# One-core hybrid kernel: the stretch up to the first scan rewritten

## What was changed

The two filling steps are taken out of the loop and written out by hand, for each engine. Batch 0 goes through the front in halves of two token tiles and through the mid stage in halves of 128 features; its delta is stored in two halves, and the first four `ddb` loads wait for the first alone. Softplus of batch 0 has its ReLU and its "1 + exp" on VectorE instead of ScalarE. Batch 1 is read into `x_back`; its scaling and its sum run on VectorE instead of GpSimd, between pieces of batch 0. The scan's input of unit 0 is made on VectorE (`first_bx`), the state's constants too. The dummy products of `stay_warm` go from 8, 2 and 18 to 7, 1 and 9. The large weights are requested ahead of batch 2's input. The core of the diff:

```diff
@@ -354,12 +357,13 @@
 
         def sp_first(e):
             x_tile = lambda b: t_in["x"][b].rearrange("(t p) d -> p t d", p=P)
+            e.dma_start(x_front, x_tile(0)).then_inc(x_in[0], 16)
             e.dma_start(vec, t_in["vec"]).then_inc(w_small, 16)
-            e.dma_start(x_front, x_tile(0)).then_inc(x_in[0], 16)
             e.dma_start(ident, t_in["ident"]).then_inc(w_small, 16)
             e.dma_start(sel, t_in["sel"]).then_inc(w_small, 16)
             e.dma_start(rows, t_in["rows"].partition_broadcast(P)).then_inc(w_small, 16)
             e.dma_start(w_in, kn(t_in["w_in"])).then_inc(w_mamba, 16)
+            e.dma_start(x_back, x_tile(1)).then_inc(x_in[1], 16)
             e.dma_start(w_xp, kn(t_in["w_xp"])).then_inc(w_mamba, 16)
             e.dma_start(w_dt[0:RANK, :], t_in["w_dt"]).then_inc(w_mamba, 16)
...
                 n = NJ * b + j
-                e.wait_ge(dd_sent, 16 * (b + 1))
+                if b == 0 and j < 4:
+                    e.wait_ge(dd_half, 16)
+                else:
+                    e.wait_ge(dd_sent, 16 * (b + 1))
...
 
-            for i in range(-2, NB + 2):
+            def first_batches():
+
+                e.wait_ge(xh_ok, 1)
+                e.dma_start(rows_of(xh_dram[0]), x_front).then_inc(xh_sent[0], 16)
+                more_weights()
+                e.wait_ge(xh_sent[0], 16)
+                e.dma_start(x_front, x_tile(2)).then_inc(x_in[0], 16)
+                ring_out(e, "xp", 0, 0)
+                e.dma_start(bc_dram[0], dbc[RANK:NR, :]).then_inc(bc_sent[0], 16)
+                bc_load(0, 0)
+                bc_load(0, 1)
+                e.wait_ge(xh_ok, 2)
+                e.dma_start(rows_of(xh_dram[1]), x_back).then_inc(xh_sent[1], 16)
+                dd_first = dd_dram[0].rearrange("(f p) c t -> p f c t", p=P)
+                e.wait_ge(du_half, 1)
+                e.dma_start(dd_first[:, 0], dd_out[:, 0]).then_inc(dd_half, 16)
+                e.wait_ge(du_ok, 1)
+                e.dma_start(dd_first[:, 1], dd_out[:, 1]).then_inc(dd_sent, 16)
+                for j in range(4):
+                    dd_load(0, j)
...
                     e.wait_ge(xn_ok, b)
-                moments(x_front, f_stats, f_mv).then_inc(f_var, 1)
-
-            def first_front():
-
-                e.wait_ge(h_raw, 1)
-                own.up(e.tensor_tensor(tok(T0), tok(T0), over_tiles(row("ln1_g")), ALU.mult))
+                moments(x_back if b == 1 else x_front, f_stats, f_mv).then_inc(f_var, 1)
+
+            def first_scale(k):
+
+                half = tok(T0)[:, 2 * k:2 * k + 2, :]
+                of_two = lambda r: r.unsqueeze(1).to_broadcast([P, 2, D])
+                e.wait_ge(h_raw if k else raw_half, 1)
+                own.up(e.tensor_tensor(half, half, of_two(row("ln1_g")), ALU.mult))
                 e.wait_ge(own.sem, own.n)
-                e.tensor_tensor(tok(T0), tok(T0), over_tiles(row("ln1_b")), ALU.add).then_inc(h_ok, 1)
-                e.wait_ge(h_ok, 1)
-                e.wait_ge(xn_ok, 1)
-                e.tensor_tensor(x_front, x_front, tok(T0), ALU.add).then_inc(xh_ok, 1)
+                e.tensor_tensor(half, half, of_two(row("ln1_b")), ALU.add).then_inc(h_ok if k else h_half, 1)
+
+            def first_sum(b):
+                e.wait_ge(h_ok, b + 1)
+                e.wait_ge(xn_ok, b + 1)
+                x = x_back if b == 1 else x_front
+                e.tensor_tensor(x, x, tok(T0), ALU.add).then_inc(xh_ok, 1)
+
+            def first_xc(f):
+                e.wait_ge(tanh_ok if f else tanh_half, 1)
+                e.wait_ge(conv_ok, f + 1)
+                e.scalar_tensor_tensor(xc[0][:, f, :], dd_out[:, f, 0, :], 1.0, feat(mid0)[:, f, :], ALU.add, ALU.mult).then_inc(xc_ok if f else xc_half, 1)
+
+            def first_relu(f):
+                ring_out(e, "dt", 0, f)
+                e.tensor_scalar(feat(mid1)[:, f, :], ring("dt", 0, f), col("dt_b", f), 0.0, ALU.add, ALU.max).then_inc(relu_ok, 1)
+
+            def first_one(f):
+                e.wait_ge(exp_first, f + 1)
+                e.wait_ge(sz_ok, 1)
+                e.tensor_scalar(dd_out[:, f, 1, :], feat(mid0)[:, f, :], 1.0, None, ALU.add).then_inc(one_ok, 1)
+
+            def first_lost(f):
+
+                e.wait_ge(one_ok, f + 1)
+                e.scalar_tensor_tensor(feat(mid0)[:, f, :], dd_out[:, f, 1, :], 1.0, feat(mid0)[:, f, :], ALU.subtract, ALU.subtract).then_inc(part_ok, 1)
+                e.wait_ge(part_ok, f + 1)
+                e.wait_ge(relu_ok, f + 1)
+                own.up(e.tensor_tensor(feat(mid1)[:, f, :], feat(mid1)[:, f, :], feat(mid0)[:, f, :], ALU.subtract))
+
+            def first_delta(f):
+                ln, w_ = dd_out[:, f, 0, :], dd_out[:, f, 1, :]
+                e.wait_ge(own.sem, own.n)
+                e.wait_ge(soft_ok if f else soft_half, 1)
+                ins = e.tensor_tensor(ln, ln, feat(mid1)[:, f, :], ALU.add)
+                if f == 0:
+                    own.up(ins)
+                    e.wait_ge(own.sem, own.n)
+                else:
+                    ins.then_inc(d_ok, 1)
+                    e.wait_ge(d_ok, 1)
+                e.tensor_tensor(w_, ln, xc[0][:, f, :], ALU.mult).then_inc(du_ok if f else du_half, 1)
+
+            def first_bx():
+
+                e.wait_ge(dd_in[0], 16)
+                e.wait_ge(bc_in[0], 32)
+                e.tensor_tensor(hb[0], ddb[0][:, 1:2, :].to_broadcast([P, 2, L]), bcb[0][:, 0, :, :], ALU.mult).then_inc(bx_first, 1)
 
             def norm_moments(src, which, var):
...
-            first_front()
-            for i in range(-1, NB + 2):
+            for k in range(2):
+                first_scale(k)
+            first_sum(0)
+            e.wait_ge(exp_A, 1)
+            e.tensor_scalar(A_neg, A_neg, -1.0, None, ALU.mult).then_inc(set_A, 1)
+            front_moments(1)
+            e.wait_ge(set_bias, 2)
+            for f in range(NF):
+                e.wait_ge(c_init, 1)
+                e.tensor_scalar(c_state[:, f, :], c_state[:, f, :], in_c2[:, f:f + 1], None, ALU.add).then_inc(c_init, 1)
+            for f in range(NF):
+                conv(0, f)
+            for f in range(NF):
+                first_xc(f)
+            e.wait_ge(h_raw, 2)
+            own.up(e.tensor_tensor(tok(T0), tok(T0), over_tiles(row("ln1_g")), ALU.mult))
+            mid_sz(0)
+            e.wait_ge(own.sem, own.n)
+            e.tensor_tensor(tok(T0), tok(T0), over_tiles(row("ln1_b")), ALU.add).then_inc(h_ok, 1)
+            for f in range(NF):
+                first_relu(f)
+            first_one(0)
+            first_one(1)
+            first_lost(0)
+            first_lost(1)
+            for f in range(NF):
+                first_delta(f)
+            first_sum(1)
+            e.wait_ge(w_gate, 64)
+            e.tensor_scalar(uh, uh, 0.5, None, ALU.mult).then_inc(set_gate, 1)
+            e.tensor_scalar(uo, uo, 0.5, None, ALU.mult).then_inc(set_gate, 1)
+            first_bx()
+            for i in range(NB + 2):
...
-            e.activation(A_neg, vec[:, c2:c2 + NJ * SG], ACT.Exp).then_inc(exp_A, 1)
+            def first_tiles(k, dst, which, done):
+
+                for t in (2 * k, 2 * k + 1):
+                    ins = e.activation(dst[:, t, :], x_front[:, t, :], ACT.Identity, scale=f_rs[:, which, t:t + 1], bias=f_nb[:, which, t:t + 1])
+                if done is not None:
+                    ins.then_inc(done, 1)
+
+            def first_square(k):
+                e.wait_ge(h_ok if k else h_half, 1)
+                for t in (2 * k, 2 * k + 1):
+                    ins = e.activation(tok(T1)[:, t, :], tok(T0)[:, t, :], ACT.Square, accum_out=f_sq[:, t:t + 1])
+                if k:
+                    ins.then_inc(sq_ok, 1)
+
+            def first_rms():
+                e.wait_ge(f_rstd, 2)
+                for t in range(NT):
+                    ins = e.activation(tok(mid0)[:, t, :], tok(T0)[:, t, :], ACT.Copy, scale=f_sq[:, t:t + 1])
+                ins.then_inc(m_ok, 1)
+
+            def first_th(f):
+                e.wait_ge(conv_ok, f + 1)
+                e.activation(dd_out[:, f, 0, :], feat(mid0)[:, f, :], ACT.Tanh).then_inc(tanh_ok if f else tanh_half, 1)
+
+            def first_exp(f):
+                ring_done(e, "dt", 0, f)
+                e.activation(feat(mid0)[:, f, :], ring("dt", 0, f), ACT.Abs, bias=col("dt_b", f)).then_inc(r_act, 1)
+                ring_out(e, "dt", 0, f)
+                e.activation(feat(mid0)[:, f, :], feat(mid0)[:, f, :], ACT.Exp, scale=-1.0).then_inc(exp_first, 1)
+
+            def first_ln(f):
+                e.wait_ge(one_ok, f + 1)
+                e.wait_ge(xc_ok, 1)
+                e.activation(dd_out[:, f, 0, :], dd_out[:, f, 1, :], ACT.Ln).then_inc(soft_ok if f else soft_half, 1)
 
...
-            for i in range(-2, NB + 2):
+            e.wait_ge(f_rstd, 1)
+            first_tiles(0, tok(T0), 1, raw_half)
+            first_tiles(1, tok(T0), 1, h_raw)
+            first_square(0)
+            first_square(1)
```

(134 more changed lines are left out.)

## The program it belongs to

```python
x0 = layernorm_plain(x)                       # input norm, no weights
h  = layernorm_plain(x0) * ln1_g + ln1_b
m  = h * rsqrt(mean(h*h) + eps) * rms_w
xi, z = split(m @ in_proj_w)
xc = silu(causal_conv4(xi) + conv_b)
dbc = xc @ x_proj_w                           # 64 for delta, 16 B, 16 C
delta = softplus(dbc[:, :64] @ dt_proj_w + dt_proj_b)
h_t = exp(delta * A) * h_{t-1} + (delta * xc) * B   # the scan, 256 x 16 states
y = sum_n h_t * C + D * xc ;  y = y * silu(z)
```

## Baseline

| | |
|---|---|
| time, median of 3 | 1632.35 us |
| time of the profiled execution | 1629.72 us |
| span of the profiled execution | 1627.9 us |
| PE busy | 1398.9 us (86%) |
| DVE busy | 1181.1 us (73%) |
| ACT busy | 884.7 us (54%) |
| POOL busy | 684.1 us (42%) |
| chain that ended last, by engine | PE 62%, DVE 20%, issue 10%, ACT 4%, POOL 2% |

### Profiler output for the unedited kernel

One profiled execution on the slowest core, in us unless ns is written; L12 is line 12 of the kernel. 1 busy time (PEld: TensorE's weight loads), 2 busy tenths in 40 slices (PEclk: granted clock), 3 DMA queues, 4 the chain that ended last, 5 costly groups with the idle time before them and its releaser, 6 DMA issues.

```text
span 1627.9 us, 17393 instructions
## 1 busy us (share of the span) xinstructions
PE 1398.9 (86%) x5576; PEld 671.8 (41%) x5576; DVE 1181.1 (73%) x1836; ACT 884.7 (54%) x1513; POOL 684.1 (42%) x400
## 2 busy tenths in 40 slices
PE   6534889999999998999957999999999999989994
PEld 2202344545353545465432333434444443434442
DVE  3698898989898998860168777676868677666225
ACT  5564858585857664622212565546565655555533
POOL 2577878787879777621314122212130212100000
PEclk9866899999999999999976999999999999999997
DMA  6515161606161515100255333333232432320044
GB/s 199 174 42 192 40 221 39 222 28 221 40 207 54 193 54 181 52 26 17 62 136 117 72 80 81 91 69 77 55 91 67 92 79 50 83 53 15 15 156 142
DMA packets 93787, 158.05 MB, mean 97 GB/s; under 512 B 8592, under 2 KB 74704, under 8 KB 90576
## 3 DMA queue, kind: packets, MB, share of 16 engines
q1 hardware_dynamic: 93696, 156.94, 33.5%
HBM read 110.91 MB, written 46.01 MB: 96 GB/s over the span
## 4 chain that ended last, share of the span: by engine, by line
PE 62%; DVE 20%; issue 10%; ACT 4%; POOL 2%; DMA 2%; SPq 0%; DVEq 0%; POOLq 0%; ACTq 0%
PE psum L990 24%; PE psum L1945 8%; PE psum L1879 7%; PE psum L1853 7%; PE psum L1824 6%; PE psum L1868 5%; DVE psum L543 5%; DVE mx L1347 4%; PE psum L1035 2%; DVE middle L505 2%; DVE hb L543 1%; DVE hb L546 1%; PE psum L1819 1%; DVE stats L1323 1%; DVE bg_stats L473 1%
## 5 line engine op out<-in xcount | busy, mean ns | idle before, releaser
L1347 DVE TENSOR_REDUCE mx<-psum 128x1 f32<-128x512 f32 x512 | 344.5, 686 | 186.1 <-PE psum L1853 183.0
L1604 ACT ACTIVATE pw<-psum 128x512 f32<-128x512 f32 x512 | 301.7, 598 | 301.7 <-PE psum L1868 299.0
L920 POOL TENSOR_TENSOR hb<-ddb,bcb 128x1024 f32<-128x1024 f32 x128 | 309.7, 2442 | 65.5 <-DVE middle L505 51.6
L543 DVE TENSOR_TENSOR_SCAN psum<-psum,hb 128x512 f32<-128x512 f32 x224 | 261.5, 1213 | 29.6 <-ACT psum L736 18.1
L1853 PE MATMUL psum<-kp,qp 96*128 96x512 bf16 x512 | 208.6, 409 | 37.7 <-DVE mx L1347 27.8
L736 ACT ACTIVATE psum<-ddb,A_neg 128x512 f32<-128x512 f32 x256 | 165.3, 681 | 79.7 <-DVE hb L546 60.2
L1868 PE MATMUL psum<-qp,kp 99*128 99x512 bf16 x512 | 199.0, 390 | 8.2 <-ACT pw L1604 6.5
L1762 POOL TENSOR_TENSOR rstd<-rstd,neg_half 128x4 f32<-128x4 f32 x16 | 16.3, 1018 | 446.5 <-DVE rstd L1332 446.5
L546 DVE TENSOR_TENSOR hb<-psum,bcb 128x1024 f32<-128x1024 f32 x112 | 137.2, 1225 | 3.9
L1879 PE MATMUL psum<-pw,v_sb 128*32 128x512 f32 x1024 | 134.7, 647 | 0.5 <-ACT pw L1604 0.5
L990 PE MATMUL psum<-back,w 128*128 128x512 f32 x256 | 115.3, 605 | 8.3 <-ACT back L752 8.3
(11 more groups left out here) (200 smaller groups left out, 2203.7 us busy)
## 6 DMA issues: line engine op xcount, KB each, us to landing
ddb<-dd SPq DMA_DIRECT2D x64, 512.0 KB, 6.1
bcb<-bc SPq DMA_DIRECT2D x32, 512.0 KB, 6.5
parts<-parts_sb SPq DMA_DIRECT2D x96, 128.0 KB
dd<-dd_out SPq DMA_DIRECT2D x8, 1024.0 KB, 4.8
qp<-parts SPq DMA_DIRECT2D x32, 256.0 KB, 8.0
kp<-parts SPq DMA_DIRECT2D x16, 384.0 KB, 4.5
x_front<-x_dram SPq DMA_DIRECT2D x8, 512.0 KB, 4.0
xh<-x_front SPq DMA_DIRECT2D x8, 512.0 KB, 4.5
```

Source lines behind the costliest of these rows:

```text
L543: e.tensor_tensor_scan(to[:, g, :], a[:, g, :], h[:, g, :], 0.0, ALU.mult, ALU.add).then_inc(scan_ok, 1)
L920: e.tensor_tensor(hb[n % NHB], ddb[k % NSLOT][:, 1:2, :].to_broadcast([P, 2, L]), bcb[q][:, 0, :, :], ALU.mult).then_inc(bx_ok, 1)
L1347: used.up(e.tensor_reduce(mx[u % 2][:, n:n + 1], bank(used.n % 2), AXIS.X, ALU.max))
L1604: e.activation(pw[n % NPW], bank(5 + n % 2), ACT.Exp, scale=HD ** -0.5).then_inc(exp_ok, 1)
```

## Forecast, written ahead of the run

It took a chain of short dependent steps to bound the kernel up to the first scan, VectorE from there on. The first scan would start 9.6 us earlier; 9.5 kept from 1632.35 us gave 1623 us, range 1617 to 1630.

## On the chip

Change in run time: -0.45%.

The change took the median from 1630.49 us (6 runs, 1628.58 to 1634.82) to 1623.15 us (6 runs, 1619.3 to 1624.61). The ratio is 0.9955 with a 95% interval of 0.9943 to 0.9967: 7.3 us less, between 5.4 and 9.3. That is inside the range, and just short of the gain of over 0.5% that the prediction gave as likeliest. The 1632.35 us from which the prediction set out are the median of the first three runs of before; with three more it is 1630.49.

What follows compares the result with a forecast made beforehand.

Steps and rivals of the forecast that it cites:

- the gain of over 0.5%: Whole kernel: faster by over 0.5%, chance 0.62; within 0.5% had 0.33, slower by over 0.5% 0.05.
- Whatever starts the first scan earlier moves all that follows by the same amount: From the first scan on: VectorE's work there is unchanged, so an earlier start moves everything behind it equally; 9.5 us kept.
- The terms up to delta: Ahead of the first scan: four shortenings bring delta complete near 42.1 us and its store out near 43.8, 8.0 earlier.
- The norm in halves: Ahead of delta: norm in halves, without waiting for the residual sum, saves about 2 us, estimated from 0.6 us half operations.
- The overlap of convolution, `xc` and its product: Ahead of delta: overlapping the convolution, xc and its product saves 1.5 us.
- The softplus in halves on two engines: Ahead of delta's store: softplus computed in halves on two engines saves about 2.2 us.
- The 4.0 us of contention: Delta's last two VectorE operations take up to 3.25 us each while GpSimd scales batch 1, 1.23 alone: 4.0 us.
- SyncE waits for batch 1's sum, so the half store gives nothing.: At delta's store: SyncE first waits for and stores batch 1's sum, so storing delta in halves gains nothing.
- From there 7.7 us pass, then 1.2 on VectorE instead of 2.3: From delta's store: 7.7 us to unit 0's input near 51.8, then 1.2 us on VectorE; first scan near 53.2.
- ScalarE should be ready near 50 and not bind.: Ahead of the first scan: ScalarE, after batch 1's transposed copy and a 1.28 us table load, is ready near 50.
- The way to the other side, TensorE's clock.: At 180 to 240 us: with 17 dummy products instead of 28 the clock could stay low, ending near 1639 us.

## Looking back

### Why the prediction was right in the time and wrong in some of its steps

The main cause of the measured 7.3 us is that the first scan starts 8.05 us earlier (62.85 to 54.80 us) and most of that reaches the end: the last scan starts 7.08 us earlier. Over the kernel before, the kernel after and six variants, first scans between 49.92 and 62.85 us go with medians between 1618.9 and 1630.5, 0.89 us of time for each us of start between the two ends. Steps of about 1 us are not resolved: first scans at 53.59 and 54.80 gave 1623.5 and 1623.15.

**"Whatever starts the first scan earlier moves all that follows by the same amount."** Right in the main. Putting batch 0's softplus back alone started the scan 3.06 us later and cost 4.2 us; requesting the feed-forward weights later, with delta's stores ahead of batch 1's, started it 4.88 us earlier than in the kernel after and gained 4.2. The amount is somewhat less than the same: between the two ends 12.93 us of first scan left 10.57 us at the last one.

**The terms up to delta.** Right in sum: delta's second half was said to be complete near 42.1 us and is at 42.3, the store's issue was said to be 43.8 and is 43.90. The norm in halves was said to give 2 us; TensorE's first transposition starts at 17.60 instead of 19.62 in the traces. Of these 2.02 us, 0.50 come from a term that the prediction did not have: the input is now requested ahead of the vector of small weights, and its first statistics start at 4.73 instead of 5.23. The overlap of convolution, `xc` and its product was said to give 1.5 us; from the first transposition to the first product with `xc` pass 11.49 us instead of 12.44, 0.95 less. Neither of the two was undone alone. The softplus in halves on two engines was said to give 2.2 us; undone alone it is worth 3.06 us of first scan. The 4.0 us of contention were real: the two last operations of delta took 3.26 and 3.25 us while GpSimd scaled batch 1, and are now four halves of 0.69 each; with batch 1's scaling back on GpSimd the two halves that ran beside it took 2.84 and 2.71. The Trainium skill, SBUF — State Buffer, section "Who interferes with whom", says that a VectorE instruction with two inputs in SBUF contends with a GpSimd instruction that reads SBUF; these durations agree.

**"SyncE waits for batch 1's sum, so the half store gives nothing."** The wait was there, but it was not the main reason. With delta's stores ahead of batch 1's, the first half store left at 41.03 instead of 43.90 us, and the first load of it could be issued only at 47.66 instead of 48.89; the first scan came 1.2 us earlier and the time stayed at 1623.5. What held it back was the DMA traffic. In the four variants with delta's stores first and the weights where they were, the half store left at 39.78 to 41.03 us, and its first load at 47.55 to 49.25, not the sooner for an earlier store. The changed kernel asks for its bytes in less time: between 44 and 48 us the engines move 405 GB/s at a share of 1.05, where before they had been idle for 4 us ahead of the store. The small store of B and C takes 5.2 us behind the weights (before 1.7), so the 2 MB of `bcb` loads leave at 36.9 us, and delta's store stands behind them. With delta's stores first and 2 MB of feed-forward weights requested later, the store of B and C took 1.7 us again, delta's store 2.9, the scan started at 49.92 and the kernel took 1618.94 us. Not all of what stands ahead is weights: batch 2's input (512 KB) is now requested at 25.84 us instead of 66.65 and lands 10.9 us later, near 36.7, just ahead of the store of B and C; it was not moved alone. The Trainium skill, DMA: Bandwidth & Descriptors, section "Queues, rings and completion order", says that each DMA engine consumes its queue in order; the order of these landings agrees.

**"From there 7.7 us pass, then 1.2 on VectorE instead of 2.3", first scan at 53.2.** This step failed in size: the scan started at 54.80, 1.6 us later. From delta's store to the arrival of its data passed 8.77 us instead of 7.7: the figure of before was read from a stretch with idle DMA engines and carried over to one with full ones. The 1.2 us on VectorE were 1.23. Behind them the scan waited 0.90 us for ScalarE, where the forecast leaves 0.2. The sum itself has a slip the other way: 43.8 and 7.7 make 51.5 and not 51.8, so by its own terms the first scan was due near 52.9.

**"ScalarE should be ready near 50 and not bind."** Wrong, by less than a microsecond. It was done with batch 1's copy at 48.0 us, sooner than forecast, but its table load of 1.28 us did not start then; it started at 52.71, when the data had come, and the decay behind it released the scan. One exponential of a single element placed ahead of the wait loaded the table at 47.98 and cut the time from data to scan from 2.13 to 1.26 us. The Trainium skill, ScalarE: Activation LUTs, section "What ACT_TABLE_LOAD costs", gives 1283 ns for the load itself, and the trace agrees. The section adds about 1380 ns of drain for every switch of tables; here the decay began 1.30 us after the load's start (52.71 to 54.01), so the 2.66 us that it gives in all did not show.

**A path the prediction did not see.** It priced the way from before to after along delta's store alone. In the kernel before, the chain of waits ran through batch 1's norm, on GpSimd and ScalarE, until 60.7 us; delta's data had come at 59.5. Delta's gain could count because the change also took GpSimd out of batch 1's path: with batch 1's scaling and sum put back on GpSimd, behind the softplus, the data was there at 51.2 us and the scan still began at 56.82, 2.95 later than with them on VectorE. The move of batch 1's norm passes into idle time was worth nothing while delta's data came near 51.7 us (first scan 53.87 with them behind the softplus, 53.59 with them ahead; 1622.05 against 1623.5 us). With the norm behind the softplus ScalarE was done with batch 1 only at 51.4 us, so where the data is there at 47.8, as with the weights requested later, that place should cost up to 3.6 us. This is an estimate from these two times and was not run.

**The way to the other side, TensorE's clock.** It did not come: the granted clock was 0.90 against 0.91 in 180 to 240 us and 0.83 in both kernels over 63 to 320 us. Ahead of the first scan it did fall, to 0.50 in 44 to 48 us where it had been 1.00 in the same stretch, but the transposition of batch 1, which runs there, took 1.94 us and before, in 56 to 60 us at 0.70, 1.97. That the fewer dummy products are harmless was read from these figures alone; they were not restored in a run.

Predicted 1623 us, measured 1623.15. That the two agree so closely is luck. The forecast gain was 9.5 us and the measured one 7.3, as the first scan gained 1.6 us less than forecast (8.05 of 9.6); the prediction set out from 1632.35 us where six runs gave 1630.49, which hides 1.9 of the 2.2 us. The runs of the kernel after spread over 5 us.

### What to carry to other kernels

Where two paths meet ahead of the work that fills the kernel, find the length of both before pricing a change to one; the chain shows only the longer one, and the shorter may end 1 us before it, as here. A transfer's time taken from a quiet stretch does not hold once the compute ahead of it is squeezed: the bytes stay, the gaps between them go, so order the loads by when they are needed and keep those needed 100 us later (the first feed-forward product starts at 164.7 us here) behind the ones on the path. In these traces the load of ScalarE's table for the decay stood behind the wait for its data; where an engine idles ahead of such a wait, try a tiny activation of the same function there.

### What the runs showed of the hardware

- Half-size VectorE operations with two inputs took longer beside GpSimd's (2.84 and 2.71 us) than whole ones alone (1.22 to 1.23 us).
- A table load of ScalarE started when the awaited data came (52.71 us), after 4.70 us of idle time; a one-element exponential ahead of the wait had it done at 49.3, and data to first scan took 1.26 us instead of 2.13.
- The same store of delta's first half, issued at 41.0 us behind the same DMAs, allowed its first load at 47.66 in one kernel and at 49.25 in another.
- With 2 MB of loads less ahead of them, a 64 KB store took 1.7 us instead of 5.2, and a 512 KB store 2.9 instead of 6.6.
